# Attention outputs: TensorE column groups by head and query half instead of head and key tile parity

### What is the reference?

```python
dot = jnp.einsum('bqhs,bkhs->bhqk', queries, keys)
attn = jax.nn.softmax(dot, axis=-1)
out = jnp.einsum('bhqk,bkhs->bqhs', attn, values).reshape(b, t, e)
return out @ W_unify + b_unify
```

### Which lines change?

The four column groups are now two heads by two query halves, and a half unit takes one key tile for all 512 queries. Each group holds whole sums over all keys, in 256 PSUM columns instead of 512. ScalarE copies 128x256, after the fourth exponential instead of the third. The fetch of the other half, its buffer and the addition are gone; a round's sums and denominators leave in eight stores instead of four, and the constant STORED counts them.

```diff
-            def pv_half(b, u, exps, side):
+            def pv_half(b, u, exps, j):
                 pe.wait_ge(st_free, NB + exps)
-                queries = slice(side * (CH // 2), (side + 1) * (CH // 2))
-                for t in range(4):
-                    h, kt = 1 - t // 2, 2 * u + t % 2
-                    mm = nc.tensor.matmul(OP[32 * (2 * h + t % 2):32 * (2 * h + t % 2) + 32, queries], VH[b][:, kt, h, :],
-                                          PR[:, u % 4 * 4 + t, queries], start=(u == 0 and side == 0),
-                                          stop=(u == U - 1 and side == 1))
-                if side == 1:
+                for n in range(4):
+                    h, side = 1 - n // 2, n % 2
+                    mm = nc.tensor.matmul(OP[64 * h + 32 * side:64 * h + 32 * side + 32, :], VH[b][:, 2 * u + j, h, :],
+                                          PR[:, u % 4 * 4 + 2 * (1 - h) + j, side * (CH // 2):(side + 1) * (CH // 2)],
+                                          start=(u == 0 and j == 0), stop=(u == U - 1 and j == 1))
+                if j == 1:
                     mm.then_inc(pv_done, 1)
...
-                            if u == 0 and t == 2:
+                            if u == 0 and t == 3:
                                 copy_parts(r % 2, i * NQ + r // 2, 4 + g * U)
...
-                    outs.fetch_other_half(sp, g, r % 2)
...
-                    outs.sum_halves(nc, pool, g, r % 2)
...
     def store(self, sp, att_scratch, den_scratch, g, par, pair, c):
-        sp.wait_ge(self.summed, g + 1)
+        sp.wait_ge(self.copied, g + 1)
         for h in range(2):
-            sp.dma_start(att_scratch[bass.ds(pair * (2 * D) + h * D, D), c * CH:(c + 1) * CH],
-                         self.O4[par][64 * h:64 * h + D, :]).then_inc(self.stored[par], 16)
-            sp.dma_start(den_scratch[bass.ds(pair * 2 + h, 1), c * CH:(c + 1) * CH],
-                         self.O4[par][64 * h + D:64 * h + D + 1, :]).then_inc(self.stored[par], 16)
+            for side in range(2):
+                row, queries = 64 * h + 32 * side, slice(c * CH + side * (CH // 2), c * CH + (side + 1) * (CH // 2))
+                sp.dma_start(att_scratch[bass.ds(pair * (2 * D) + h * D, D), queries],
+                             self.O4[par][row:row + D, :]).then_inc(self.stored[par], 16)
+                sp.dma_start(den_scratch[bass.ds(pair * 2 + h, 1), queries],
+                             self.O4[par][row + D:row + D + 1, :]).then_inc(self.stored[par], 16)
```

More of the change, by code:

```diff
@@ L37 @@
 ROW = C + 2
+STORED = 8 * 16
 class Chain:
@@ L945, in attention_phase @@
         PR, DEN, RD = outs.PR, outs.DEN, outs.RD
-        O4, OB = outs.O4, outs.OB
+        O4 = outs.O4
         MPART = [sb("max_parts0", [P, 2, 4, 4]), lead.MPART]
@@ L954, in attention_phase @@
         SA = [ps(f"scores_q{h}", [P, 2 * CH]) for h in range(2)]
-        OP = ps("o_psum")
+        OP = ps("o_psum", [P, CH // 2])
         filled = sem("probs_filled")
@@ L970, in attention_phase @@
         pv_done = sem("pv_unit_done")
-        o_copied, rows_in, o_done, att_out = outs.copied, outs.rows_in, outs.summed, outs.stored
+        o_copied, att_out = outs.copied, outs.stored
         cleared = sem("expert_rows_cleared")
@@ L1019, in denominators @@
             def denominators(pair, half, even, odd):
-                sp.wait_ge(att_out[0], 64 * (1 + even))
-                sp.wait_ge(att_out[1], 64 * (1 + odd))
+                sp.wait_ge(att_out[0], STORED * (1 + even))
+                sp.wait_ge(att_out[1], STORED * (1 + odd))
                 for h in range(2):
@@ L1069, in _ @@
                 .then_inc(ones_in, 16)
-            sp.wait_ge(vfilled, 5)
+            sp.wait_ge(vfilled, 4)
             rows = DISP.rearrange("(n p r) c -> n p (r c)", p=P, r=4)
@@ L1081, in _ @@
                 sp.wait_ge(mrow_loaded[b], 64 * (NP * NQ // 2))
-                sp.wait_ge(att_out[b], 64 * (1 + NP * NQ // 2))
+                sp.wait_ge(att_out[b], STORED * (1 + NP * NQ // 2))
             sp.wait_ge(recip_out, 32 * (1 + 2 * NP))
@@ L1087, in _ @@
         def _(pool):
-            fills = [(ZERO[:, :, :], 0.0), (VH[1][:, :, :, :], 1.0), (OB[:, :], 0.0), (EMPTY[:, :, :], 0.0),
+            fills = [(ZERO[:, :, :], 0.0), (VH[1][:, :, :, :], 1.0), (EMPTY[:, :, :], 0.0),
                      (EMPTY[:, :, C + 1:ROW].bitcast(I32), 1 << 20)]
@@ L1185, in _ @@
             pe.wait_ge(filled, 1)
-            pe.wait_ge(vfilled, 3)
+            pe.wait_ge(vfilled, 2)
             for n in range(4):
-                nc.tensor.matmul(OP[32 * n:32 * n + 32, :], VH[1][:, 0, 0, :], PR[:, 12 + n, :], start=True, stop=False)
+                nc.tensor.matmul(OP[32 * n:32 * n + 32, :], VH[1][:, 0, 0, :], PR[:, 12 + n, 0:CH // 2], start=True, stop=False)
             def body(i, last):
@@ L1195, in _ @@
             halves(body)
-            for side in range(2):
-                pv_half(1, U - 1, count(NP // 2 - 1, HALF - 1, U - 2, 3) + 1, side)
+            for j in range(2):
+                pv_half(1, U - 1, count(NP // 2 - 1, HALF - 1, U - 2, 3) + 1, j)
         @block.scalar
@@ L1201, in copy_parts @@
             def copy_parts(par, stored, units):
-                act.wait_ge(att_out[par], 64 * (1 + stored))
+                act.wait_ge(att_out[par], STORED * (1 + stored))
                 act.wait_ge(pv_done, units)
@@ L1223, in _ @@
             for b in range(2):
-                act.sem_inc(att_out[b], 64)
+                act.sem_inc(att_out[b], STORED)
             for t in range(FIRST):
@@ L1281, in __init__ @@
         self.DEN, self.RD = sb("denominators", [P, 32]), sb("recip_den", [P, 32])
-        self.O4 = [sb(f"o_parts{b}", [P, CH]) for b in range(2)]
-        self.OB = sb("o_other_half", [P, CH])
+        self.O4 = [sb(f"o_sides{b}", [P, CH // 2]) for b in range(2)]
         self.AT = [sb(f"attention_t{k}", [P, KC, CH]) for k in range(4)]
@@ L1286, in __init__ @@
         self.WU, self.NW = sb("w_unify", [P, KC, C]), NW
-        self.copied, self.rows_in, self.summed = sem("o_copied"), sem("o_other_half_in"), sem("o_summed")
+        self.copied = sem("o_copied")
         self.stored = [sem(f"o_and_denominators_out{b}") for b in range(2)]
@@ L1290, in __init__, with store @@
         self.in_ = [sem(f"attention_and_recip_in{k}") for k in range(4)]
-    def fetch_other_half(self, sp, g, par):
+    def store(self, sp, att_scratch, den_scratch, g, par, pair, c):
         sp.wait_ge(self.copied, g + 1)
         for h in range(2):
[L1295 to L1302, removed]
-        sp.wait_ge(self.summed, g + 1)
-        for h in range(2):
-            sp.dma_start(att_scratch[bass.ds(pair * (2 * D) + h * D, D), c * CH:(c + 1) * CH],
-                         self.O4[par][64 * h:64 * h + D, :]).then_inc(self.stored[par], 16)
-            sp.dma_start(den_scratch[bass.ds(pair * 2 + h, 1), c * CH:(c + 1) * CH],
-                         self.O4[par][64 * h + D:64 * h + D + 1, :]).then_inc(self.stored[par], 16)
+            for side in range(2):
[4 more added lines that the diff above has]
+                             self.O4[par][row + D:row + D + 1, :]).then_inc(self.stored[par], 16)
     def load_rows(self, sp, att_scratch, n):
@@ L1353, in _ @@
         def _(sp):
-            outs.fetch_other_half(sp, NP * NCH, 0)
             outs.store(sp, att_scratch, den_scratch, NP * NCH, 0, NP, NCH - 1)
-            sp.wait_ge(outs.stored[0], 64 * (2 + NP * NCH // 2))
+            sp.wait_ge(outs.stored[0], STORED * (2 + NP * NCH // 2))
             half = slice(T // 2, T)
@@ L1379, in _ @@
         def _(pool):
-            outs.sum_halves(nc, pool, NP * NCH, 0)
             nc.gpsimd.memset(YT[:, :, 0:1], 0.0).then_inc(at_ready, 1)
```

### What did one profiled run look like?

The page is one execution under the profiler, slowest core; times in us unless marked ns, Lnnn a source line. Parts: engine busy times, 40 slices in busy tenths (PEclk is TensorE's granted clock), DMA queues, the critical chain, the costliest instruction groups (busy, mean ns, idle before and its releaser), DMA issues. The chain is left out here.

```text
span 3903.8 us, 76145 instructions
## 1 busy us (share of the span) xinstructions
PE 3751.1 (96%) x31366; PEld 1950.6 (50%) x31366; DVE 3315.4 (85%) x3513; ACT 2728.3 (70%) x4940; POOL 450.1 (12%) x395
## 2 busy tenths in 40 slices
PE   8799899999999999999999999999999859999998
PEld 6487333333333333333333333333335638888887
DVE  6566799999999999999999999999984847756664
ACT  2454688888888888888888888888886522223332
POOL 0133200000000000000000000000002314102323
PEclk9899899999999999999999999999999979999999
DMA  4810322022122022112202112210013010104332
GB/s 142 235 31 17 111 29 29 6 32 28 11 25 34 10 20 29 20 13 25 32 6 32 28 10 26 33 10 7 10 30 84 1 50 31 32 21 131 78 79 39
DMA packets 301691, 157.87 MB, mean 40 GB/s; under 512 B 218397, under 2 KB 273507, under 8 KB 298800
## 3 DMA queue, kind: packets, MB, share of 16 engines
q1 hardware_dynamic: 289072, 142.49, 19.3%
q0 software_dynamic: 12288, 10.70, 1.7%
HBM read 86.46 MB, written 64.18 MB: 39 GB/s over the span
## 5 line engine op out<-in xcount | busy, mean ns | idle before, releaser
L1208 ACT ACTIVATE probs<-attention_scores_t_sums 128x512 f32<-128x512 f32 x4096 | 2216.6, 597 | 283.0 <-PE attention_scores_t_sums L1132 202.5
L1242 DVE TENSOR_REDUCE max_parts<-attention_scores_q_sums 128x1 f32<-128x1024 f32 x1008 | 1226.0, 1223 | 25.1 <-PE attention_scores_q_sums L1126 20.6
L1242 DVE TENSOR_REDUCE attention_max_parts<-attention_scores_q_sums 128x1 f32<-128x1024 f32 x992 | 1209.3, 1224 | 16.2 <-PE attention_scores_q_sums L1126 11.4
L1132 PE MATMUL attention_scores_t_sums<-q_operand,k_operand 50*128 50x512 f32 x2048 | 753.2, 446 | 14.2 <-ACTq L1222 14.0
L1132 PE MATMUL attention_scores_t_sums<-attention_q_operand,attention_k_operand 50*128 50x512 f32 x2048 | 752.0, 445 | 0.0
L1126 PE MATMUL attention_scores_q_sums<-attention_k_operand,attention_q_operand 48*128 48x512 f32 x2048 | 745.4, 443 | 0.0
L1126 PE MATMUL attention_scores_q_sums<-k_operand,q_operand 48*128 48x512 f32 x1952 | 712.2, 444 | 0.0
L1141 PE MATMUL attention_o_psum_sums<-probs,attention_v_heads 128*32 128x256 f32 x8208 | 655.6, 392 | 3.5 <-ACT o_parts L1204 0.4
L1141 PE MATMUL attention_o_psum_sums<-probs,v_heads 128*32 128x256 f32 x8192 | 654.4, 391 | 3.2
L1126 PEld LDWEIGHTS attention_scores_q_sums<-attention_k_operand,attention_q_operand 48*128 48x128 f32 x2048 | 301.6, 185 | 421.4 <-DVE attention_max_parts L1242 183.1
L1126 PEld LDWEIGHTS attention_scores_q_sums<-k_operand,q_operand 48*128 48x128 f32 x1952 | 288.3, 185 | 403.6 <-DVE attention_max_parts L1242 171.9
(11 more groups left out here) (321 smaller groups left out, 4616.4 us busy)
## 6 DMA issues: line engine op xcount, KB each, us to landing
o_other_half<-o_parts SPq DMA_DIRECT2D x130, 64.0 KB, 2.0
expert_rows<-attention_empty_rows SPq DMA_DIRECT2D x16, 516.0 KB, 5.6
v_scratch<-value_chunk SPq DMA_DIRECT2D x16, 512.0 KB, 5.1
w_whole<-in_L_ffn_ew SPq DMA_DIRECT2D x8, 1024.0 KB, 7.3
experts_w_whole<-in_L_ffn_ew SPq DMA_DIRECT2D x8, 1024.0 KB, 5.4
q_operand<-q_scratch SPq DMA_DIRECT2D x24, 256.0 KB, 4.8
k_operand<-k_scratch SPq DMA_DIRECT2D x24, 256.0 KB, 6.4
attention_q_operand<-q_scratch SPq DMA_DIRECT2D x24, 256.0 KB, 4.8
```

The lines of the kernel that those rows point to most:

```text
L1132: nc.tensor.matmul(ST[bank_n][:, :], KOP[b][64 * h:64 * h + ROWS + 2, kt * P:(kt + 1) * P], QOP[b][64 * h:64 * h + ROWS + 2, c * CH:(c + 1 ...
L1208: nc.scalar.activation(PR[:, tile, :], ST[bank_n][:, :], ACT.Exp).then_inc(st_free, 1)
L1242: nc.vector.tensor_reduce(MPART[par][:, h, u // 4, u % 4:u % 4 + 1], SA[h][:, :], AX.X, ALU.max)\
```

### How long did it take before?

| | |
|---|---|
| median of three runs | 3906.01 us |
| the profiled execution (its span) | 3903.8 us |
| TensorE, VectorE, ScalarE, GpSimd busy | 96%, 85%, 70%, 12% of the span |
| exponentials (L1208) | 4096, 597 ns each |
| row maxima (L1242) | 2000, about 1223 ns each; idle before them 41.3 us, of it 32.0 us for TensorE's scores |
| copies of the output sums (L1204) | 65, 586 ns each, from 434.4 to 2975.8 us |
| sums of the halves on GpSimd (L1300) | 65, 1282 ns each |

### What was predicted before the run?

The prediction took TensorE and VectorE, going in step at 1.23 us per output half, to bound the rounds, with gain only at the copy. 3906 minus 14.5 (rounds) minus 1.5 (behind the last round) gave 3890 us, range 3877 to 3903.

### Faster or slower?

Run time stayed within half a per cent, down by 0.43%.

The changed kernel takes 3890.81 us (median of four runs, 3884.35 to 3896.69), the kernel before 3907.93 us in the same comparison. The ratio is 0.9957, with a 95% interval of 0.9941 to 0.9973: faster by 0.43%, or about 17 us.

What follows compares the result with a forecast made beforehand.

Steps and rivals of the forecast that it cites:

- only the copy matters: TensorE and VectorE in step at 1.23 us; gain possible only at the once-per-round copy, 23 us over 64 rounds at stake.
- two delays at the end of a round: VectorE idle 0.17 and 0.19 us around the copy; the second goes, of the first between nothing and 0.1 us.
- This term: Gain at the copy in attention's rounds: 0.19 to 0.29 us per round, 12 to 18 us in all.
- when the copy starts: ScalarE's copy, after the fourth exponential, starts at about 1507.75 and ends at 1508.05 to 1508.2.
- The last chain: After the last round, fetch and GpSimd sum stand ahead of the last denominators; up to 1.6 us come back.
- The rival: Output halves grow by 0.015 us in each of 2048, costing 31 us, time 3921 us; chance of slower 0.06.
- The sum: Whole-kernel time: 3906 minus 14.5 minus 1.5, or 3890 us.

### Why was the prediction right?

**The cause.** The change gains because ScalarE's copy of the output sums, once per round, no longer breaks the step of TensorE and VectorE. A round of attention is one pair of heads and 512 queries, and its 32 output halves (the matmuls with the values, half a unit each) start 1.23 us apart, about as long as one of VectorE's row maxima takes. The copies, one per round, were 39.72 us apart and are 39.41 us apart, 0.31 us less in each of 64 rounds, 19.8 us in all. Of these 0.31 us the shorter copy (256 columns, 378 ns instead of 586) gives 0.22 and the later place 0.09: with the old place alone put back the copies were 39.50 us apart and the time 3897.21 us, and in the kernel before with its copy of 512 columns moved to the new place they were 39.63 us apart and the time 3900.34, both against 3907.32 of the kernel before. With both put back, but the matmuls regrouped and the fetch gone, the kernel was at 39.72 us between copies and 3905.72 us; none of the gain of the rounds is left.

**That only the copy matters.** The prediction read from equal steps of 1.23 us that a gain can come only where the step breaks. That held: inside a round the step is still 1.23 us, and VectorE's idle time ahead of the row maxima between 1000 and 2800 us fell from 25.1 to 10.8 us, 0.32 us in each of these 45 rounds. With the fetch and the sum alone left out the copies stayed 39.72 us apart.

**How the copy hurts.** The prediction named two delays at the end of a round, 0.17 us for the next output half, which waits for the copy, and 0.19 us for the half behind it, whose score tiles wait for the late exponentials. Both were seen apart, though what released that late tile is named in no view. With the short copy at the old place the first was gone and the second was 0.14 us; with the long copy at the new place the second was gone and the first was 0.26 us. The delays add up to the rounds: 32 steps of 1.23 us are 39.36 us, and with delays of 0.36 us before, 0.14 with the short copy alone, 0.26 with the move alone and 0.05 with both, that makes 39.72, 39.50, 39.62 and 39.41 us; measured were 39.72, 39.50, 39.63 and 39.41. A copy that is only moved trades one delay for the other, which is why the move alone is worth just 6 us.

**The size.** This term was too small: 0.19 to 0.29 us per round, 14.5 us taken, and 0.31 us, 19.8 us, measured. What was off is when the copy starts. The prediction laid ScalarE's operations end to end: the copy was to start when the fourth exponential had ended, 1.01 us after the last output half of the round begins (1507.75 against 1506.74), and to end about where it had ended. But the operations overlap: the copy starts 0.12 us before the exponentials ahead of it end (1112.36, against 1110.22 plus 2.26), so 0.85 us after that output half begins. Its length, 0.38 us, lay inside the 0.32 to 0.43 us of the estimate, whose upper end alone had been read from a row. So the new copy ends 1.23 us after the start of the last output half, where the old one ended after 1.35 us (1506.74 to 1508.09) and the prediction had 1.31 to 1.46. The first delay fell from 0.17 to 0.05 us instead of staying between 0.07 and 0.17.

**The last chain.** The prediction gave up to 1.6 us for the fetch and the sum behind the last round. The chain did shorten, from 24.26 to 22.42 us, but the time does not show it. TensorE still waited there, 2.16 us, since the matmuls ahead came earlier too. The stretch from the last copy to the gated layer was 233.2 us before and 235.8 us after; over eight profiles it was 233.2 and 237.6 us in the two kernels with fetch and sum and 234.5 to 236.5 us in the six executions without. With only fetch and sum left out the kernel took 3907.55 us against 3907.32. In this stretch TensorE falls to 1.2 GHz now and then: the same 16 matmuls took 3.72 us before, where the granted clock was 1.00 of full speed, and 5.29 us after, where it was 0.50 for most of them. Such differences move the stretch by as much as the term; whether 1.5 us are hidden below stays open.

**The rival.** Output halves that grow because both add into the same 256 columns would have shown in the step. They still take 0.64 us in the records and start 1.23 us apart, and with the matmuls regrouped but the copy as it was the copies stayed 39.72 us apart.

**The sum.** 3906 minus 14.5 minus 1.5 gave 3890 us, and 3890.81 was measured. That the total is so close is partly luck: the sum has 5 us too little in the rounds, perhaps 1.5 us too much behind them, and single executions of the changed kernel spread from 3884.35 to 3896.69 us. A part of that spread is the start. TensorE was granted 1.2 GHz for between 10 and 36 us after attention's first score tile, in different executions, which made the first interval between copies 39.7 to 50.6 us long. Two profiled executions of the changed kernel took 3894.9 and 3883.8 us, and 9.3 us of these 11.1 lie in that interval (50.57 and 41.24 us). In a second set of runs the changed kernel took 3888.03 us against 3908.76, 20.7 us less, near the 19.8 us of the rounds.

### What carries over to other kernels?

When two engines go in step, look for the place in the loop where the step breaks, and read from the timeline which later instruction each delay holds; there an off-path engine's single operation sets the time. A copy that frees an accumulator is on the path twice: whoever needs the accumulator waits for its end, and whatever stands behind it in its engine's queue starts late. Here shortening it helped both, moving the long copy mostly traded one delay for the other, and the better of the two places tried was behind the operation that would otherwise have waited.

### What did the runs show of the hardware?

At the old place ScalarE's copy out of PSUM took 586 ns with 512 columns and 372 ns with 256, at the new place 592 and 378 ns: 214 ns for 256 columns at either place, 0.84 ns a column, so some 0.16 us does not depend on the width. The Trainium skill's page "ScalarE: Activation LUTs", section "What ACT_TABLE_LOAD costs", has 186 ns and 0.833 ns an element for an ACTIVATE without pointer operands, and has back-to-back ACTIVATEs overlap by about 93 ns. The traces agree on the cost of an element; the copies lie 3 to 7% below the 612 and 399 ns that the page's figures give, and ScalarE's operations around the copy overlap by 0.11 to 0.13 us where nothing else holds them.

After a pause of 14 us at the start of attention TensorE was granted 1.2 GHz, and full clock came 10 to 36 us after the first score tile, though its rows are without a gap for most of that stretch; the same kernel had 36 us in one execution and 14 us in another. The Trainium skill's page "TensorE: Matmul & The Clock Gate", section "What's actually happening", calls the slow start run-variable and puts its cost below 1% of a typical kernel's span. The trace agrees on both: the longest made the first interval between copies 11.2 us longer than the others here, 0.3% of 3895 us, but that is more than half of what the change gains, so single executions of the two kernels can't be compared by their totals.
